# A decoder of five attention stages and two expert layers: fewer constants ahead of the start, and the last items taken in twos

## Chip, core and metric

One core of a Trainium2 chip runs the whole program. The metric is the device time of one execution in microseconds (us), the median of three runs. Time of the kernel before: 1566.12 us (1561.94 to 1567.14).

## What is computed

The input x is 32 sequences of 128 tokens with 128 features. Six blocks follow each other, each on the layer-normalised x and added to it again; cut to what matters here:

```python
x = x + attn(norm(x))              # 16 heads, causal window of 64, output bias
x = x + xattn(norm(x), ctx)        # keys and values from a context
x = x + ffn(norm(x))               # an inner attention, then 16 experts, two chosen per token
x = x + attn(norm(x))              # causal, rotary positions
x = x + xattn(norm(x), ctx, mask)  # masked keys
x = x + ffn(norm(x))               # 8 experts, two chosen per token, weighted by their softmax
```

The last step of the last block is, for each token, the sum of its two experts' output rows with two weights, added to x. That sum is the "mix" below, and its result is the output.

## The kernel before, in words

**Engines.** The program is written out by hand as one instruction stream per engine: SP (which issues nearly all transfers), TensorE (PE), ACT, VectorE (DVE) and POOL, with semaphores between them. An item is one sequence of 128 tokens. The five attention stages run item by item in a software pipeline over all engines (`attention`), in two segments; after the segments of stages 0 to 2 and of stages 3 and 4 come the expert layers (`experts`), tile by tile of 512 rows. The experts' output rows are scattered to `expert_out` in HBM, two rows per token beside each other.

**Opening.** SP issues in program order: x chunk 0 of four (`load_x`, L331, each 512 KB in rows of 512 bytes), then 13 constants (L336 to L342), then x chunks 1 to 3. Among the constants are all weights (22 matrices, 1408 KB), the masks (four of them, each repeated four times along the row, 1024 KB, into the space of `probs`), and small tables down to 4 KB. All engines begin with `start` (L318): it waits until all 13 constants have landed and until 37 setup instructions are done. VectorE does nearly all of the setup (L1186 to L1229): some memsets first, then, behind its own wait for all constants, the masks in bf16 (L1199), `steps_of` (L1201, L1204), the `shift` buffers (12 instructions on 64 partitions each, L1209 to L1213), and small tables. After setup SP issues one small transfer into `steps_of` (L346); TensorE waits for that (`ones_in`), then runs 24 matmuls on constants whose result nobody reads (`warm_up`, L491), and then the first transpose. SP's queue works in order: what SP issues for L346 stands behind the x chunks.

**End.** When the last expert tile's rows are back in HBM (`rows_are_back`, L350), SP runs a loop over 32 items (L465 to L477): `fetch` (L356) waits until the item four before is mixed, then loads the two expert rows of each token (128 KB) into one of four slots of `moved`; three items later SP waits until that item is mixed and stores it (64 KB, L473). VectorE's `mix` (L1175) waits for the item's fetch, then runs two instructions (L1178, L1181) with a wait between them, as the second reads what the first wrote.

`steps` (L240) writes the first items out, puts groups of four in a hardware loop, and writes the rest out; `item` (L254) gives the item for a step and a lag. The fetch's core is:

```python
apart(sp, (mix_done, B * l + b + 1 - len(gathered[l])))
sp.dma_start(moved[l][:, p].rearrange("p k d -> p (k d)"),
             of_token[l][bass.ds(b, 1)].rearrange("b p w -> (b p) w"))
```

Of the kernel before, what the change touches and what calls it, by code (L numbers as in the profile page):

```python
# [30 lines left out]
ALU = mybir.AluOpType  # L31
# [56 lines left out]
def build(nc, x_in, ctx_in, keymask_in, weights_in, cols_in, out_bias_in, router_in, pack0_in, pack1_in,  # L88
# [7 lines left out]
    with ExitStack() as ctx:  # L96
# [15 lines left out]
        masks = sb("masks", [128, 2, 2, S], BF16)  # L112
        steps_of = sb("steps_of", [128, 2, 64], BF16)
        zeros_bf = sb("zeros_bf", [128, 64], BF16)
        ones_bf = sb("ones_bf", [128, 512], BF16)
        row_head = sb("row_head", [128, 2 * PER])
        upper_head = sb("upper_head", [128, 2 * PER])
        quad_head = sb("quad_head", [128, PER])
# [33 lines left out]
        probs = sb("probs", [128, 2, H, S])  # L152
        masks_f32 = probs[:, 0].rearrange("p h s -> p (h s)")
        o_sb = sb("o_sb", [128, 2, 2, S])
# [39 lines left out]
        weight = sb("weight", [128, 2, B])  # L194
        moved = [sb(f"moved{l}", [128, (2, 4)[l], 2, D]) for l in range(2)]

# [8 lines left out]

        const_in, setup_done, zero_in, rows_zero_in, v_pair_zero, steps_base, key_steps_done, key_steps_in, ones_in = (sem(n) for n in "const_in setup_done zero_in rows_zero_in v_pair_zero steps_base key_steps_done key_steps_in ones_in".split())
        x_in_sem = [sem(f"x_in{c}") for c in range(4)]
# [113 lines left out]

        N_CONST, SETUP = 13, 37
        layer_of = {2: 0, 4: 1}
# [5 lines left out]
        def _(sp):  # L329
# [4 lines left out]
            load_x(0)  # L334
            for dst, src in ((ident, ident_in), (weights, weights_in), (cols, cols_in), (out_bias, out_bias_in),
                             (row_head, row_head_in), (upper_head, upper_head_in), (rope, rope_in),  # L336
                             (router, router_in), (iotas, iotas_in),
                             (lower, lower_in)):
                sp.dma_start(dst[:], src).then_inc(const_in, 16)
            sp.dma_start(carry[:, :, 0], carry_in).then_inc(const_in, 16)  # L340
            sp.dma_start(masks_f32, masks_in.rearrange("p m c -> p (m c)")).then_inc(const_in, 16)
            sp.dma_start(key_f32[:], keymask_in.rearrange("o (p f) -> (o p) f", p=128)).then_inc(const_in, 16)  # L342
            for c in range(1, 4):
                load_x(c)
            sp.wait_ge(setup_done, SETUP)
            sp.dma_start(steps_of[63:128:64, CAUSAL, :], ones_bf[0:2, 0:64]).then_inc(ones_in, 16)  # L346
# [118 lines left out]
            if stop > 5:  # L465
                def body(t, par):
                    b, _ = item(t, par, 0)
                    if b is not None:
                        fetch(1, b, par)
                    b, _ = item(t, par, 3)  # L470
                    if b is not None:
                        sp.wait_ge(mix_done, b + (B + 1))
                        sp.dma_start(out[bass.ds(b, 1)].rearrange("b t d -> t (b d)"), x_all[:, b, :]) \  # L473
                            .then_inc(written, 16)
                rows_are_back(1)
                steps(sp, 3, body)
                sp.wait_ge(written, 16 * B)  # L477
            else:
                sp.wait_ge(resid_done, B * min(stop, 5))
                if stop > 2:  # L480
                    sp.wait_ge(mix_done, B)
                sp.dma_start(out.rearrange("b t d -> t b d"), x_all[:]).then_inc(written, 16)
                sp.wait_ge(written, 16)
# [3 lines left out]
        def _(pe):  # L487
# [73 lines left out]
            def attention(segment):  # L561
                everything = B * (segment[-1] + 1)

                def body(n_, t, par):
# [48 lines left out]
                    if a is not None:  # L613
                        st, wts = STAGES[an], (lambda i: weights[:, 4 * an + i, :])
                        cross = sum(y["cross"] for y in STAGES[:an])
                        src = ctxT if st["cross"] else xT
# [113 lines left out]
        def _(act):  # L730
# [128 lines left out]
            def experts(l):  # L859
# [25 lines left out]
                steps(act, 3, body, m["tiles"], 4)  # L885

            start(act)
            for l, segment in enumerate(SEGMENTS):
# [6 lines left out]
        def _(dve):  # L895
# [238 lines left out]
            def experts(l):  # L1134
# [38 lines left out]
                steps(dve, 3, body, m["tiles"], 4)  # L1173

            def mix(l, b, p):  # L1175

                dve.wait_ge(gathered[l][p], (b // len(gathered[l]) + 1) * 16)
                dve.scalar_tensor_tensor(out=x_all[:, b, :], in0=moved[l][:, p, 0, :], scalar=weight[:, 0, bass.ds(b, 1)],  # L1178
                                         in1=x_all[:, b, :], op0=ALU.mult, op1=ALU.add).then_inc(mix_half, 1)
                dve.wait_ge(mix_half, B * l + b + 1)  # L1180
                dve.scalar_tensor_tensor(out=x_all[:, b, :], in0=moved[l][:, p, 1, :], scalar=weight[:, 1, bass.ds(b, 1)],  # L1181
                                         in1=x_all[:, b, :], op0=ALU.mult, op1=ALU.add).then_inc(mix_done, 1)


            for ap, v in ((ones_bf[:], 1.0), (negmax[:], 0.0), (zeros_bf[:], 0.0)):
                dve.memset(ap, v).then_inc(setup_done, 1)  # L1186
# [6 lines left out]
            dve.wait_ge(const_in, 16 * N_CONST)  # L1193
            each = masks_f32.rearrange("p (m c) -> p m c", m=4)
            dve.tensor_scalar(key_bf[:], key_f32[:], BIG / SCALE, -BIG / SCALE, ALU.mult, ALU.add).then_inc(key_steps_done, 1)
            halves = (slice(0, 64), slice(64, 128))
            for rows in halves:
                for half in range(2):
                    dve.tensor_copy(masks[rows, :, half, :], each[halves[half], 0:4:2, 0:S]).then_inc(setup_done, 1)  # L1199
            for rows in halves:  # L1200
# [4 lines left out]
                .then_inc(setup_done, 1)  # L1205
            for rows in halves:
                same, last = ident[rows, rows], ident[rows, rows.stop - 1:rows.stop]
                for p in range(2):
                    dve.tensor_scalar(shift[rows, p, 0].rearrange("p h (c q) -> p (h c) q", c=2),  # L1209
                                      same.unsqueeze(1).to_broadcast([64, H, 64]), -BIG, None, ALU.mult).then_inc(setup_done, 1)  # L1210
                    dve.tensor_scalar(shift[rows, p, 1, :, 0:64], last.unsqueeze(1).to_broadcast([64, H // 2, 64]),
                                      -BIG, None, ALU.mult).then_inc(setup_done, 1)
                    dve.tensor_scalar(shift[rows, p, 1, :, 64:128], same.unsqueeze(1).to_broadcast([64, H // 2, 64]),  # L1213
                                      -BIG, None, ALU.mult).then_inc(setup_done, 1)
            dve.tensor_copy(ident_bf[:], ident[:]).then_inc(setup_done, 1)
# [21 lines left out]
            if stop > 5:  # L1237

                with dve.Fori(0, B // 4) as i:
                    for u in range(4):  # L1240
                        mix(1, i * 4 + u, u)

# [188 lines left out]
```

## Time and profile before

| What | us |
|---|---|
| median of three runs | 1566.12 |
| lowest and highest run | 1561.94, 1567.14 |
| the profiled execution's own time | 1564.57 |
| its span, first to last instruction | 1562.7 |
| all constants landed | 14.2 |
| setup done, PE's first matmul | 22.9, 24.63 |
| first fetch of the end, end of the span | 1516.08, 1562.7 |

The profile is of one execution. PE, PEld, DVE, ACT and POOL are TensorE's matmuls and weight loads, VectorE, ScalarE and GpSimd; SPq is the queue processor from which SP issues transfers. A timeline row gives start, duration, engine, line, operation and tile, and in brackets the idle time before it with what ended it. The chain of waits follows the work that ended last back from the end. TensorE's clock has two levels, and a granted clock of 1.00 is 2.4 GHz, 0.50 is 1.2 GHz. Most matmuls stand under one helper's line, L489.

### The profile page before, as it was taken

The numbers are of one execution on the slowest core, as the hardware profiler recorded it, in microseconds if no ns is written. First come the engines' busy times: TensorE is split into PE (matmuls) and PEld (weight loads), VectorE is DVE, ScalarE is ACT, GpSimd is POOL, SyncE is SP. The second block draws the span as 40 slices with busy tenths as digits, with TensorE's granted clock in tenths as the row PEclk, the third lists the DMA queues.
The fourth block names the chain that finished last, engine by engine and source line by source line (L and its number), as shares of the span: only waits on it lengthen the run. The fifth ranks groups of instructions, "written<-read, shape, count | busy, mean of one in ns | idle before, by whom it ended". The sixth has DMA issues, their size and how long they took to land.

```text
span 1562.7 us, 45963 instructions
## 1 busy us (share of the span) xinstructions
PE 1285.6 (82%) x13571; PEld 789.4 (51%) x13572; DVE 963.1 (62%) x2536; ACT 845.0 (54%) x1934; POOL 787.1 (50%) x1438
## 2 busy tenths in 40 slices
PE   3999998888998888369967888889988883999950
PEld 1455555555555554247744444445555552577740
DVE  3677777777788888332216777777888884111114
ACT  1566667666776776244414555555776762544410
POOL 2444444444457777715544444334477776254540
PEclk9899999999999999679987999999999995899985
DMA  4111114444211111146620000000011110555534
GB/s 136 44 43 48 42 58 114 109 109 109 70 30 40 35 41 36 35 134 187 192 68 12 19 17 18 18 17 9 15 34 32 28 28 30 140 155 150 145 97 136
DMA packets 109603, 108.66 MB, mean 70 GB/s; under 512 B 29940, under 2 KB 87156, under 8 KB 109236
## 3 DMA queue, kind: packets, MB, share of 16 engines
q1 hardware_dynamic: 100404, 88.60, 20.7%
q0 software_dynamic: 9088, 18.70, 3.3%
q8 instruction: 55, 0.90, 0.2%
q14 instruction: 56, 0.46, 0.1%
HBM read 55.53 MB, written 50.60 MB: 68 GB/s over the span
## 4 chain that ended last, share of the span: by engine, by line
PE 50%; issue 16%; POOL 11%; DVE 9%; ACT 5%; DMA 3%; SPq 2%; POOLq 1%; DVEq 1%; ACTq 0%
PE out_bank L489 16%; PE score L489 15%; PE in_bank L489 8%; PE rowmax L489 6%; DVE negmax L920 4%; POOL expert_in L1345 4%; POOL k_masked L1317 2%; ACT probs L738 2%; POOL rstd L1290 2%; PE in_bank L587 2%; DVE prod L1014 1%; PE rowmax L705 1%; PE out_bank L647 1%; PE in_bank L593 1%; DMA moved<-expert_out 1%
## 5 line engine op out<-in xcount | busy, mean ns | idle before, releaser
L920 DVE TENSOR_REDUCE negmax<-rowmax 128x8 bf16<-128x1024 f32 x320 | 391.4, 1223 | 99.2 <-PE rowmax L489 96.4
L738 ACT ACTIVATE probs<-score 128x1024 f32<-128x1024 f32 x320 | 327.9, 1025 | 86.3 <-PE score L489 85.8
L1257 POOL DMA_INDIRECT expert_out<-rows_out,out_row x156 | 150.6, 966 | 185.8 <-issue 128.2
L1317 POOL TENSOR_TENSOR k_masked<-kT,quad_head 128x512 bf16<-128x512 f32 x160 | 166.3, 1039 | 125.3 <-ACT kT L819 120.7
L872 ACT ACTIVATE hidden<-score,pack 128x512 f32<-128x512 f32 x156 | 106.4, 687 | 149.7 <-PE score L489 148.9
L489 PE MATMUL rowmax<-k_masked,q_bf 32*128 32x512 bf16 x640 | 126.5, 389 | 72.2 <-POOL k_masked L1317 39.5
L489 PE MATMUL out_bank<-probs,v_pair 128*32 128x128 f32 x5120 | 174.8, 277 | 6.1 <-issue 2.9
L489 PE MATMUL score<-q_rows,kT 32*128 32x512 f32 x1280 | 178.0, 625 | 0.0
L1280 POOL TENSOR_SCALAR vareps<-moments 128x1 f32<-128x1 f32 (+1 forms) x174 | 40.1, 230 | 258.0 <-DVE moments L989 239.3
L1345 POOL DMA_INDIRECT expert_in<-r_x,dest x128 | 132.4, 1035 | 55.9 <-issue 55.0
L489 PEld LDWEIGHTS out_bank<-probs,v_pair 128*32 128x32 f32 x5120 | 133.4, 110 | 34.1 <-issue 22.0
L489 PE MATMUL score<-rowsT,pack 128*128 128x512 f32 x312 | 145.3, 610 | 3.6 <-issue 1.9
L489 PEld LDWEIGHTS rowmax<-k_masked,q_bf 32*128 32x128 bf16 x640 | 32.1, 91 | 205.1 <-issue 130.9
L793 ACT ACTIVATE o_sb<-out_bank 128x256 f32<-128x256 f32 x160 | 61.3, 383 | 130.4 <-PE out_bank L489 122.4
L1290 POOL TENSOR_TENSOR rstd<-vareps,neghalf 128x1 f32<-128x1 f32 (+1 forms) x174 | 106.3, 611 | 43.0 <-POOL vareps L1280 42.8
L833 ACT ACTIVATE xn<-x_all,negmr,rstd 128x128 f32 (+1 forms) x160 | 81.9, 512 | 53.3 <-POOL negmr L1294 53.3
L489 PE MATMUL in_bank<-xT,weights 128*128 128x128 f32 x640 | 102.0, 283 | 0.4 <-ACT attT L784 0.2
L1036 DVE SCALAR_TENSOR_TENSOR q_rows<-in_bank,cols,quad_head 128x512 f32<-128x512 f32 x128 | 92.6, 723 | 11.7 <-ACT q_bf L824 11.2
L489 PEld LDWEIGHTS score<-rowsT,pack 128*128 128x128 f32 x312 | 58.1, 197 | 63.6 <-issue 62.0
L489 PEld LDWEIGHTS in_bank<-xT,weights 128*128 128x128 f32 x640 | 86.8, 197 | 3.3 <-issue 1.2
L1169 DVE TENSOR_TENSOR rows_out<-in_bank,pack 128x512 f32<-128x512 f32 x20 | 13.8, 692 | 114.3 <-PE in_bank L489 114.3
L489 PE MATMUL rowmax<-masks,ident_bf 64*64 64x512 bf16 x768 | 80.6, 410 | 0.0
(171 smaller groups left out, 2432.6 us busy)
## 6 DMA issues: line engine op xcount, KB each, us to landing
expert_in<-hidden SPq DMA_DIRECT2D x32, 524.1 KB
tile_rows<-expert_in SPq DMA_DIRECT2D x55, 258.0 KB, 3.7
pack<-in_pack SPq DMA_DIRECT2D x39, 320.0 KB
pack<-in_pack SPq DMA_DIRECT2D x39, 258.0 KB, 3.1
shift<-negmaxT SPq DMA_DIRECT2D x544, 1.0 KB
expert_in<-hidden SPq DMA_DIRECT2D x32, 258.0 KB
moved<-expert_out SPq DMA_DIRECT2D x64, 128.0 KB, 2.0
ctxT<-in_ctx SPq DMA_DIRECT2D x64, 64.0 KB, 2.7
```

The lines of the kernel that those rows point to most:

```text
L489: return pe.matmul(dst, lhsT, rhs, start=first, stop=last)
L738: act.activation(probs[:, kp, 2 * PER * pair:2 * PER * pair + 2 * PER, :].rearrange("p h q -> p (h q)"), score[:, 2 * pair:2 * pair + 2, : ...
L793: act.activation(o_sb[:, fp].rearrange("p j q -> p (j q)"), out_bank[:, 0:256], ACT.Copy) \
L833: act.activation(xn[:, ep, :], x_all[:, e, :], ACT.Identity, bias=negmr[:, 1 - ep, 0:1], scale=rstd[:, 1 - ep, 0:1]).then_inc(xn_done, 1)
L872: act.activation(hidden[:, p, f, 0:R], score[:, f, 0:R], ACT.Gelu, bias=pack1[:, p, F + f:F + f + 1]).then_inc(gelu_done, 1)
L920: dve.tensor_reduce(of_pair, rowmax[:].rearrange("p b (h k) -> p b h k", k=S), X_AXIS, ALU.max, negate=True).then_inc(max_done, 1)
L1036: dve.scalar_tensor_tensor(out=q_rows[:, a4], in0=in_bank[:, Q_COLS].unsqueeze(1).to_broadcast([128, PER, S]), scalar=cols[:, COL_BQ + an: ...
L1257: pool.indirect_dma_start(out=eout[l], out_offset=bass.IndirectOffsetOnAxis(ap=out_row[:, par, r:r + 1].bitcast(U32), axis=0), in_=rows_ou ...
L1280: ins = pool.tensor_scalar(vareps[:, slot, which], moments[:, slot, which, 1], EPS, None, ALU.add)
L1290: ins = pool.tensor_tensor(rstd[:, slot, which], vareps[:, slot, which], neghalf[:, which], ALU.pow)
L1317: pool.tensor_tensor(k_masked[:, ap], kT[:, a4, :].unsqueeze(1).to_broadcast([128, PER, S]), head_of_row, ALU.mult).then_inc(k_masked_done, 1)
L1345: pool.indirect_dma_start(out=xin[layer_of[wn]], out_offset=bass.IndirectOffsetOnAxis(ap=dest[:, wp, q:q + 1].bitcast(U32), axis=0), in_=r ...
```

## The change

It has five parts. Of the masks only the two used ones, unrepeated, are loaded (128 KB). Of the weights only the four matrices of stage 0 are loaded among the constants (256 KB); the other 18 (1152 KB) follow the x chunks, and TensorE waits for them before stage 1. Four constants (`out_bias`, `rope`, `router`, `carry`) are issued from ACT's queue, `upper_head` is dropped, and the order on SP is new. ACT runs one Exp on a zeroed buffer before `start`, so that its table is loaded there. The shift buffers are written in 6 instructions of 128 partitions, from a 128x64 tile `diagonal` that one addition makes. At the end, fetch, mix and store take two items at a time, with eight slots in place of four, and the second mix instruction of both items stands behind one wait.

```diff
-        masks_f32 = probs[:, 0].rearrange("p h s -> p (h s)")
+        masks_f32 = probs[:, 0, 0:2, :]
-        moved = [sb(f"moved{l}", [128, (2, 4)[l], 2, D]) for l in range(2)]
+        moved = [sb(f"moved{l}", [128, (2, 8)[l], 2, D]) for l in range(2)]
-        N_CONST, SETUP = 13, 37
+        N_CONST, SETUP = 12, 31
 # SP, opening
             load_x(0)
-            for dst, src in ((ident, ident_in), (weights, weights_in), (cols, cols_in), (out_bias, out_bias_in),
-                             (row_head, row_head_in), (upper_head, upper_head_in), (rope, rope_in),
-                             (router, router_in), (iotas, iotas_in),
-                             (lower, lower_in)):
-                sp.dma_start(dst[:], src).then_inc(const_in, 16)
-            sp.dma_start(carry[:, :, 0], carry_in).then_inc(const_in, 16)
-            sp.dma_start(masks_f32, masks_in.rearrange("p m c -> p (m c)")).then_inc(const_in, 16)
-            sp.dma_start(key_f32[:], keymask_in.rearrange("o (p f) -> (o p) f", p=128)).then_inc(const_in, 16)
+            for dst, src in ((ident[:], ident_in), (lower[:], lower_in), (masks_f32, masks_in[:, 0:4:2, 0:S]), (iotas[:], iotas_in),
+                             (row_head[:], row_head_in), (key_f32[:], keymask_in.rearrange("o (p f) -> (o p) f", p=128)),
+                             (cols[:], cols_in), (weights[:, 0:4], weights_in[:, 0:4])):
+                sp.dma_start(dst, src).then_inc(const_in, 16)
             for c in range(1, 4):
                 load_x(c)
+            sp.dma_start(weights[:, 4:NW], weights_in[:, 4:NW]).then_inc(weights_in_sem, 16)
             sp.wait_ge(setup_done, SETUP)
 # SP, end
-                    b, _ = item(t, par, 0)
+                    b, _ = item(t, par, 0, B // 2)
                     if b is not None:
-                        fetch(1, b, par)
-                    b, _ = item(t, par, 3)
+                        apart(sp, (mix_done, 2 * b + (B + 2 - 8)))
+                        sp.dma_start(moved[1][:, 2 * par:2 * par + 2].rearrange("p b k d -> p b (k d)"),
+                                     of_token[1][bass.ts(b, 2)].rearrange("b p w -> p b w")).then_inc(gathered[1][par], 16)
+                    b, _ = item(t, par, 2, B // 2)
                     if b is not None:
-                        sp.wait_ge(mix_done, b + (B + 1))
-                        sp.dma_start(out[bass.ds(b, 1)].rearrange("b t d -> t (b d)"), x_all[:, b, :]) \
+                        sp.wait_ge(mix_done, 2 * b + (B + 2))
+                        sp.dma_start(out[bass.ts(b, 2)].rearrange("b t d -> t b d"), x_all[:, bass.ts(b, 2), :]) \
                             .then_inc(written, 16)
-                steps(sp, 3, body)
-                sp.wait_ge(written, 16 * B)
+                steps(sp, 2, body, B // 2)
+                sp.wait_ge(written, 16 * (B // 2))
 # TensorE
+                        if an == 1 and isinstance(a, int) and a == 0:
+                            pe.wait_ge(weights_in_sem, 16)
 # ACT, ahead of start
+            for dst, src in ((out_bias[:], out_bias_in), (rope[:], rope_in), (router[:], router_in), (carry[:, :, 0], carry_in)):
+                act.dma_start(dst, src).then_inc(const_in, 16)
+            act.wait_ge(warm_done, 1)
+            act.activation(rden[:, 0, :], rden[:, 1, :], ACT.Exp).then_inc(warm_done, 1)
             start(act)
 # VectorE, the end's items (called in a hardware loop of 4 turns with 4 pairs each)
+            def mix_two(j, s):
+
+                dve.wait_ge(gathered[1][s], (j // 4 + 1) * 16)
+                for k, done in ((0, mix_half), (1, mix_done)):
+                    for q in range(2):
+                        b = 2 * j + q
+                        dve.scalar_tensor_tensor(out=x_all[:, b, :], in0=moved[1][:, 2 * s + q, k, :],
+                                                 scalar=weight[:, k, bass.ds(b, 1)], in1=x_all[:, b, :],
+                                                 op0=ALU.mult, op1=ALU.add).then_inc(done, 1)
+                    if k == 0:
+                        dve.wait_ge(mix_half, 2 * j + (B + 2))
 # VectorE, setup
+            dve.memset(rden[:, 1, :], 0.0).then_inc(warm_done, 1)
-                    dve.tensor_copy(masks[rows, :, half, :], each[halves[half], 0:4:2, 0:S]).then_inc(setup_done, 1)
+                    dve.tensor_copy(masks[rows, :, half, :], masks_f32[halves[half]]).then_inc(setup_done, 1)
-            for rows in halves:
-                same, last = ident[rows, rows], ident[rows, rows.stop - 1:rows.stop]
-                for p in range(2):
-                    dve.tensor_scalar(shift[rows, p, 0].rearrange("p h (c q) -> p (h c) q", c=2),
-                                      same.unsqueeze(1).to_broadcast([64, H, 64]), -BIG, None, ALU.mult).then_inc(setup_done, 1)
...
+            dve.tensor_tensor(diagonal[:], ident[:, 0:64], ident[:, 64:128], ALU.add).then_inc(diagonal_done, 1)
+            dve.wait_ge(diagonal_done, 1)
+            for p in range(2):
+                dve.tensor_scalar(shift[:, p, 0].rearrange("p h (c q) -> p (h c) q", c=2),
+                                  diagonal[:].unsqueeze(1).to_broadcast([128, H, 64]), -BIG, None, ALU.mult).then_inc(setup_done, 1)
...
```

## Rows read from the trace of the kernel before

**Rows 1.** The page's first lines: span; busy time, share, instructions of the engines.

```profile
span 1562.7 us, 45963 instructions
PE 1285.6 (82%) x13571; PEld 789.4 (51%) x13572; DVE 963.1 (62%) x2536; ACT 845.0 (54%) x1934; POOL 787.1 (50%) x1438
```

**Rows 2.** The chain of waits, from 0 to 80 us: start, us, what.

```profile
22.93 1.56 DMA steps_of<-ones_bf
...
24.63 8.11 PE rowmax L489 x24
32.74 0.12 PE in_bank L587
```

**Rows 3.** The timeline of the opening, VectorE: start, us, engine, line, operation.

```profile
14.23 0.18 DVE L1195 TENSOR_SCALAR key_bf<-key_f 128x32 bf16<-128x32 f32 x1 [9.15 <-DMA key_f<-in_keymask]
...
16.19 0.68 DVE L1209 TENSOR_SCALAR shift<-ident 64x1024 bf16<-64x1024 f32 x1
...
18.84 0.69 DVE L1209 TENSOR_SCALAR shift<-ident 64x1024 bf16<-64x1024 f32 x1
...
21.66 0.15 DVE L1216 TENSOR_TENSOR quad_head<-row_head 128x4 f32<-128x4 f32 x1
...
22.61 0.29 DVE L1228 SCALAR_TENSOR_TENSOR token_ids<-iotas,first_ids 128x32 f32<-128x32 f32 x2
```

**Rows 4.** Transfer rate from 0 to 60 us, in 40 slices of 1.5 us.

```profile
GB/s 0 85 387 439 398 324 353 404 296 296 290 241 18 0 0 0 6 0 0 0 0 0 0 0 0 0 0 0 7 2 175 1 12 2 175 1 1 2 32 146
```

**Rows 5.** SP's transfer issues, 0 to 30 us: start, us, engine, line.

```profile
1.81 0.42 SPq L339 DMA_DIRECT2D weights<-in_weights  x1
2.28 0.43 SPq L339 DMA_DIRECT2D cols<-in_cols  x1
...
8.03 5.79 SPq L331 DMA_DIRECT2D x_all<-in_x  x3
```

**Rows 6.** Transfers from 0 to 60 us: count, KB each, median us to landing.

```profile
x_all<-in_x SPq DMA_DIRECT2D x4, 512.0 KB, 8.4
...
cols<-in_cols SPq DMA_DIRECT2D x1, 10.5 KB, 6.7
```

**Rows 7.** The timeline of the warm-up, ACT and PE's weight loads.

```profile
26.91 0.49 ACT L833 ACTIVATE xn<-x_all,negmr,rstd 128x128 f32<-128x128 f32 x1
...
30.13 2.11 PEld L489 LDWEIGHTS rowmax<-ones_bf,ident_bf 128*128 128x128 bf16 x10 [0.28 <-issue]
```

**Rows 8.** Stretches: us, PE, PEld, DVE, ACT, POOL busy, granted clock, DMA.

```profile
34.00:36.00 2.00, 0.31 (x4) 0.12 (x2) 0.95 (x2) 1.03 (x4) 1.30 (x2) 1.00 0.00 0
48.00:50.00 2.00, 2.00 (x14) 0.29 (x6) 0.54 (x3) 0.70 (x1) 0.79 (x2) 0.50 0.05 10
```

**Rows 9.** The timeline of the end, SP and VectorE.

```profile
1516.08 1.77 SPq L359 DMA_DIRECT2D moved<-expert_out  x4
1518.31 0.35 DVE L1178 SCALAR_TENSOR_TENSOR x_all<-moved,weight,x_all 128x128 f32 x1 [10.60 <-DMA moved<-expert_out]
1518.82 0.35 DVE L1181 SCALAR_TENSOR_TENSOR x_all<-moved,weight,x_all 128x128 f32 x1 [0.17 <-DVE x_all L1178]
...
1519.95 0.35 DVE L1178 SCALAR_TENSOR_TENSOR x_all<-moved,weight,x_all 128x128 f32 x1
1519.97 0.34 SPq L359 DMA_DIRECT2D moved<-expert_out  x1
...
1557.58 0.34 SPq L359 DMA_DIRECT2D moved<-expert_out  x1
```

**Rows 10.** Transfers from 1515 to 1563 us: queue's share of 16 engines; landings.

```profile
q1 hardware_dynamic: 9216, 6.30, 45.8%
moved<-expert_out SPq DMA_DIRECT2D x32, 128.0 KB, 2.0
out<-x_all SPq DMA_DIRECT2D x32, 64.0 KB, 1.7
```

**Rows 11.** The page's transfer issues: count, KB each, median us to landing.

```profile
tile_rows<-expert_in SPq DMA_DIRECT2D x55, 258.0 KB, 3.7
```

More of the change, by code:

```diff
@@ L113, in build @@
         steps_of = sb("steps_of", [128, 2, 64], BF16)
+        diagonal = sb("diagonal", [128, 64])
         zeros_bf = sb("zeros_bf", [128, 64], BF16)
@@ L116, in build @@
         row_head = sb("row_head", [128, 2 * PER])
-        upper_head = sb("upper_head", [128, 2 * PER])
         quad_head = sb("quad_head", [128, PER])
@@ L203, in build @@
         rows_out = sb("rows_out", [128, 2, 4, D])
-        const_in, setup_done, zero_in, rows_zero_in, v_pair_zero, steps_base, key_steps_done, key_steps_in, ones_in = (sem(n) for n in "const_in setup_done zero_in rows_zero_in v_pair_zero steps_base key_steps_done key_steps_in ones_in".split())
+        const_in, setup_done, zero_in, rows_zero_in, v_pair_zero, steps_base, key_steps_done, key_steps_in, ones_in, weights_in_sem, warm_done, diagonal_done = (sem(n) for n in "const_in setup_done zero_in rows_zero_in v_pair_zero steps_base key_steps_done key_steps_in ones_in weights_in_sem warm_done diagonal_done".split())
         x_in_sem = [sem(f"x_in{c}") for c in range(4)]
@@ L1193, in _ @@
             dve.wait_ge(const_in, 16 * N_CONST)
-            each = masks_f32.rearrange("p (m c) -> p m c", m=4)
             dve.tensor_scalar(key_bf[:], key_f32[:], BIG / SCALE, -BIG / SCALE, ALU.mult, ALU.add).then_inc(key_steps_done, 1)
@@ L1205, in _ @@
                 .then_inc(setup_done, 1)
-            for rows in halves:
-                same, last = ident[rows, rows], ident[rows, rows.stop - 1:rows.stop]
-                for p in range(2):
-                    dve.tensor_scalar(shift[rows, p, 0].rearrange("p h (c q) -> p (h c) q", c=2),
-                                      same.unsqueeze(1).to_broadcast([64, H, 64]), -BIG, None, ALU.mult).then_inc(setup_done, 1)
[L1211 to L1214, printed above, removed]
+            dve.tensor_tensor(diagonal[:], ident[:, 0:64], ident[:, 64:128], ALU.add).then_inc(diagonal_done, 1)
[3 more added lines that the diff above has]
+                                  diagonal[:].unsqueeze(1).to_broadcast([128, H, 64]), -BIG, None, ALU.mult).then_inc(setup_done, 1)
+                dve.tensor_scalar(shift[:, p, 1, :, 0:64], diagonal[:, 63:64].unsqueeze(1).to_broadcast([128, H // 2, 64]),
+                                  -BIG, None, ALU.mult).then_inc(setup_done, 1)
+                dve.tensor_scalar(shift[:, p, 1, :, 64:128], diagonal[:].unsqueeze(1).to_broadcast([128, H // 2, 64]),
+                                  -BIG, None, ALU.mult).then_inc(setup_done, 1)
             dve.tensor_copy(ident_bf[:], ident[:]).then_inc(setup_done, 1)
@@ L1237, in _ @@
             if stop > 5:
-                with dve.Fori(0, B // 4) as i:
+                with dve.Fori(0, B // 8) as i:
                     for u in range(4):
-                        mix(1, i * 4 + u, u)
+                        mix_two(i * 4 + u, u)
         @block.gpsimd
```

## The prediction

> **What bounds the kernel now.** The page's first lines give the span and the busy times [rows 1]: PE is busy 82% of the span, so most of the 1562.7 us cannot be touched by an edit that leaves the stages alone, and the change leaves them alone. It touches the first 25 us and the last 47, in both of which PE stands still, so I read these two stretches and not the averages.
>
> The opening, in the chain of waits [rows 2]: the first link is the small steps_of transfer at 22.93, then the warm-up matmuls from 24.63, and only at 32.74 the first transpose. The reader is to see that whatever ends the setup earlier moves everything behind it. VectorE's timeline [rows 3] splits the 22.93: VectorE waits for constants until 14.23 (named there: the last one, key_f), then runs setup instructions with hardly a gap until 22.9. The transfer rates by slice of 1.5 us [rows 4] show that the constants wait for bytes: from 3 us on the rate is 324 to 439 GB/s, without a hole, until 12 us.
>
> The end, in the last stretch's timeline [rows 9]: the first fetch is issued at 1516.08, the last instruction's data has landed at 1562.7: 46.6 us for 32 items. Fetches come from SP at 1519.97 and 1557.58 with 27 intervals between them, 1.39 us each. VectorE needs less: it starts items 0.82 us apart when their data is there (1518.31 to 1519.95, two items). The transfers need less too: 45.8% of 16 engines [rows 10]. So SP is the bound: per item two issues of 0.35 with their waits and address arithmetic, and 0.7 from an issue to the next one.
>
> **The opening, step by step.** Constants and the first x chunk are 3636 KB of 1024 bytes before (3.72 million bytes), and 1585 KB after (1.62 million): 1152 KB of weights, 896 KB of masks and upper_head's 4 leave. Summing the slices, 1.62 million bytes have moved at 6.6 us and 3.72 million at 12.5; the last landing came at 14.2, 1.7 later. So I put the constants' landing at 6.6 + 1.7 = 8.3 us, 5.9 earlier. Bounds: not before the bytes have moved, 6.6; and not after SP's ninth issue (the third is at 1.81, one follows each 0.47 [rows 5], so 4.6) lands as slowly as cols did in the burst, 6.7 us [rows 6], that is 11.3. I stay with 8.3, as it comes from bytes and most of the 6.7 was queueing behind them.
>
> Four issues go to ACT's queue. The slices show a byte bound, so I count nothing for the second queue: SP's issues end at 5 us, before the bytes have moved. The Trainium skill, in DMA: Bandwidth & Descriptors, section Issuing engines are not separate DMA queues, says that transfers from several engines share the same 16 DMA engines and that a second issuer saves issue time alone. By that rule this part could give four issues of 0.47, 1.9 us, at the very most, and the sum below would be 24.4; by the rows it gives nothing, and the sum is 22.5. No run here shows it alone.
>
> VectorE's setup: 12 shift instructions become 6 of the same free size. The first six take from 16.19 to 18.84, 2.65 us [rows 3], so another 2.65 leave. Added are one 128x64 add, its wait, and the masks read in another place (same shapes). The add lies between the 128x4 one (0.15) and a shift instruction (0.68); with a wait of about 0.15 I take 0.35, at most 0.8. So setup shrinks by 2.3 us, from 8.7 to 6.4, and ends at 14.7 in place of 22.9.
>
> Then SP issues steps_of, which PE waits for. **The queue is the catch:** in front of it stand now three x chunks (1.57 million bytes) and the other weights (1.18 million). Before, SP stood 5.79 us in the three x issues [rows 5], so it is through at about 5 + 6 = 11, not late. The bytes: from 6.6, x at 296 GB/s (slices 9 to 11, when x ran) takes 5.3, weights at about 400 take 2.9, together until 14.8. That is the moment when setup ends. So the queue costs nothing to 0.3, but it also caps this part: constants that land earlier than 8.3 give no more. With 1.7 from steps_of's issue to the first matmul (22.93 to 24.63), PE starts at 16.7 in place of 24.63: **7.9 us less**, between 4.9 (constants at 11.3) and 8.3.
>
> Edits with no price. ACT's table load lies before the first xn, which ends at 27.4 [rows 7], while PE warms up until 32.74; so it was hidden by 5 us, and moving it gives nothing. ACT's four issues, 1.9 us, and the early Exp come ahead of `start`, where ACT only waits; should they end behind the setup, they would still have those 5 us. The wait for the other weights stands before stage 1's first projection, some 200 us after they land. VectorE's new memset (0.1) comes before the constants are in.
>
> **The end, step by step.** Per pair of items SP issues as much as it did per item, so it could run 16 pairs at 1.39 us. VectorE needs for a pair two items' 1.64 less one wait (0.17 [rows 9]): 1.47. The transfers, 6.3 million bytes at 45.8% of 46.7 us, need 21.4 us, 1.34 per pair. All three are close, so the latency decides. SP issues fetch t+1 after pair t-2 is mixed and stored: out issue and fetch issue 0.7, landing L, VectorE's wake-up about 0.15, mix 1.47. This is a loop over three pairs: (2.32 + L) / 3 per pair. L was 2.0 for 128 KB [rows 10]. For 256 KB I add 128 KB at the engines' full rate (6.3 million bytes in 21.4 us, 0.45) and half of the doubled store ahead of it, 0.2: L = 2.7. Nearest rows for its bounds: the 128 KB fetch itself (2.0), and the 258 KB tile_rows load amid other traffic (3.7 [rows 11]). With 2.7 a pair takes 1.67 us. First pair mixed 2.7 + 0.15 + 1.47 = 4.3 after the first fetch, the sixteenth 5 x 5.02 = 25.1 later, then the last store: 0.45 and 1.7 [rows 10], with twice the bytes 1.9; loop turns some 0.3. Sum 32.0 in place of 46.6: **14.6 us less**. With L = 2.0, VectorE's 1.47 binds: 3.6 + 15 x 1.47 + 2.4 = 28.0, 18.6 less. With L = 3.7: 5.3 + 30.1 + 2.6 = 38.0, 8.6 less.
>
> **Sum.** 7.9 + 14.6 = 22.5 us. The profiled execution took 1564.57 (span 1562.7), so it would be 1542.1; from the median of the three runs, 1566.12, it would be 1543.6. I take 1543.
>
> **Rivals.**
> 1. *The pairs' landing takes most of the tail's gain.* L is 3.7 or more because stores and fetches now fill one queue. For it: 45.8% of the engines over 46.6 us is 67% over 32. Against: tile_rows' 3.7 came amid weight loads. 8.6 + 7.9 = 16.5: 1548 to 1550.
> 2. *The opening is held by the queue.* Weights and x fall behind their rates, and steps_of lands late. For it: 2.75 million bytes stand ahead of it with 0 us to spare. At the lowest rate of that stretch, 241 GB/s, they end at 18.0, PE starts near 19.7, 4.9 less: 1546.
> 3. *The clock falls otherwise.* Of the warm-up's 24 matmuls the last ten loads stand 0.21 us apart and the 14 before them 0.42 [rows 2, 7], which is 1.2 and 2.4 GHz for 512 columns; later, after a stretch with PE busy 0.31 of 2 us, the granted clock is 0.50 until 50 us [rows 8]. Where the rise and the fall lie may shift with PE's start: warm-up between 24 x 0.21 = 5.1 and 24 x 0.42 = 10.1, in place of 8.1, and a change of that size, of either sign, in the slow stretch. I take 3 us either way: 1540 or 1546. The Trainium skill, in TensorE: Matmul & The Clock Gate, section What's actually happening, says the gate's observation is free-running and does not restart with a kernel; by it an earlier start alone can move the rise. One execution here cannot show it.
> 4. *Slower: the bigger fetch queues.* Place: SP's loop at the end. Price: the x loads, 512 KB in short rows under load, took 8.4 us to land [rows 6]; with L = 8.4 three pairs take 10.7, the end 10.0 + 53.6 + 2.4 = 66.0, 19.4 more, less the opening's 7.9: 1577. It decides from 6 L + 15.6 = 54.5, L = 6.5 on. Against: the 128 KB fetches land in 2.0 with the engines half busy.
> 5. *One part does nothing.* If the 512-byte mask rows or the small constants set the landing, and not bytes, only setup's 2.3 and the end's 14.6 stay: 1549.
>
> **How the numbers follow.** Chances: forecast 0.60, rival 1 0.16, rival 2 0.09, rival 3 0.07, rival 4 0.02, rival 5 0.05, none of these 0.01. Low end: both best bounds, 8.3 + 18.6 = 26.9, from 1564.57 give 1537.7; with rival 3's gain 1535. High end: worst bounds, 4.9 + 8.6 = 13.5, from the median 1552.6, with a run's spread (1561.94 to 1567.14) 1554. That holds all but rival 4 and unlucky sums. 0.3% of 1566 is 4.7 us, about what a measurement of this kernel can tell from no change; only rival 4, or a tail without gain beside rival 5, falls short of it: faster 0.95, same 0.03, slower 0.02.
>
> **What would show it.** The changed profile should show key_bf near 8.3 and not 14.2; three shift rows twice; steps_of issued near 14.7, PE's first matmul near 16.7 and the first transpose 8 us behind it; no idle PE before stage 1 with the weights as releaser; at the end fetches 1.6 to 1.7 us apart, VectorE idle some 0.2 a pair with the fetch as releaser, and 32 us from first fetch to end. steps_of landing over 2 us after its issue would mean rival 2; fetch landings over 3.5, rival 1. The middle should be the same to some 3 us; another duration there would make the forecast wrong however its steps come out.

## The result and the profile after

The changed kernel takes 1545.76 us (1544.85 to 1546.83, four runs) against 1565.08 of the kernel before in the same runs: a ratio of 0.988, with a 95% interval of 0.986 to 0.990. It is 1.2% faster, 19.3 us by the medians; 1543 with a range of 1535 to 1554 was forecast. Two executions, one of the kernel before beside e5 to e8 (1627.05 us) and one of e12 (1598.48 us), ran at a granted clock of 0.89, where the others show 0.92 to 0.95, and are left out of the medians below. The two profiled spans differ by 17.7 us, and they can be taken apart.

The page's first lines of the changed kernel answer to [rows 1]; the busy times of PE are the same to 1 us, so no work has left, only waiting.

```profile
span 1545.0 us, 45789 instructions
PE 1284.6 (83%) x13571; PEld 789.1 (51%) x13572; DVE 958.9 (62%) x2532; ACT 846.7 (55%) x1935; POOL 789.2 (51%) x1438
```

The opening's timeline of the changed kernel (SP, VectorE, PE and ACT; start, us, engine, line) answers to [rows 3, 5, 7] and to the chain in [rows 2].

```profile
5.32 0.43 SPq L338 DMA_DIRECT2D weights<-in_weights  x1
5.79 2.83 SPq L331 DMA_DIRECT2D x_all<-in_x  x3
8.67 1.88 SPq L341 DMA_DIRECT2D weights<-in_weights  x1
8.85 0.18 DVE L1212 TENSOR_SCALAR key_bf<-key_f 128x32 bf16<-128x32 f32 x1 [3.74 <-DMA weights<-in_weights]
...
10.81 0.22 DVE L1223 TENSOR_TENSOR diagonal<-ident 128x64 f32<-128x64 f32 x1
11.06 0.69 DVE L1226 TENSOR_SCALAR shift<-diagonal 128x1024 bf16<-128x1024 f32 x1
...
13.62 0.22 DVE L1232 CAST ident_bf<-ident 128x128 bf16<-128x128 f32 x1
...
15.02 0.65 SPq L343 DMA_DIRECT2D steps_of<-ones_bf  x1
...
17.05 8.15 PE L488 MATMUL rowmax<-ones_bf,ident_bf 128*128 128x512 bf16 x24 [17.05 <-DMA steps_of<-ones_bf]
...
17.72 0.49 ACT L834 ACTIVATE xn<-x_all,negmr,rstd 128x128 f32<-128x128 f32 x1 [13.24 <-POOL negmr L1311]
...
25.04 0.27 PE L586 MATMUL in_bank<-ident,xn 128*128 128x128 f32 x1
```

The constants are in at 8.85 in place of 14.23, and the last of them is now the weights of stage 0. Setup takes 6.17 us (8.85 to 15.02) in place of 8.70. From the issue of steps_of to PE's first matmul it is 2.03 in place of 1.70. PE starts 7.58 us earlier. xn ends at 18.2 and is then waited for by nobody for 6.8 us, since PE still warms up.

The transfer rate of the changed kernel from 0 to 60 us, in 40 slices of 1.5 us, answers to [rows 4]:

```profile
GB/s 0 100 302 340 252 314 299 297 340 414 258 6 0 0 0 0 0 0 0 0 0 0 0 7 2 177 0 12 2 174 3 1 2 39 139 18 2 182 0 1
```

Summed up, 1.62 million bytes have moved at 7.9 us, and what stands ahead of steps_of is through at a little over 16 us, about 1 us after steps_of was issued.

The end's timeline of the changed kernel answers to [rows 9], and its transfers to [rows 10]; the second fence is the transfer view from 1500 us on (count, KB each, median us to landing).

```profile
1510.03 1.71 SPq L467 DMA_DIRECT2D moved<-expert_out  x3
1512.92 0.61 DVE L1186 SCALAR_TENSOR_TENSOR x_all<-moved,weight,x_all 128x128 f32 x2 [11.31 <-DMA moved<-expert_out]
...
1515.28 0.38 SPq L467 DMA_DIRECT2D moved<-expert_out  x1
...
1522.88 0.61 DVE L1186 SCALAR_TENSOR_TENSOR x_all<-moved,weight,x_all 128x128 f32 x2 [0.15 <-DVE x_all L1186]
1523.69 0.39 SPq L472 DMA_DIRECT2D out<-x_all  x1
1524.33 0.61 DVE L1186 SCALAR_TENSOR_TENSOR x_all<-moved,weight,x_all 128x128 f32 x2 [0.84 <-DMA moved<-expert_out]
1524.44 0.38 SPq L467 DMA_DIRECT2D moved<-expert_out  x1
...
1537.78 0.40 SPq L467 DMA_DIRECT2D moved<-expert_out  x1
```

```profile
moved<-expert_out SPq DMA_DIRECT2D x16, 256.0 KB, 3.2
out<-x_all SPq DMA_DIRECT2D x16, 128.0 KB, 2.5
```

From the first fetch to the end of the span it is 35.0 us in place of 46.6, 11.6 less. Fetches come 1.88 us apart (1515.28 to 1537.78, 12 intervals). VectorE still waits for the fetch in 14 of the 16 pairs, as in the row at 1524.33; a fetch now takes 3.2 us to land. And a fetch follows the end of a mix by about 1 us: the pair mixed at 1523.49 (1522.88 + 0.61) is stored at 1523.69, and the next fetch is issued at 1524.44.

So 7.6 + 11.6 = 19.2 us came from the two ends, and the profiled spans show 17.7: between PE's first matmul and the first fetch of the end the changed kernel's profiled execution is 1.5 us longer (1493.0 against 1491.5). Ten of the experiments below give this stretch again with the same work in it.

### The profile page after: what moved, and what is told of

It reads as the page before. It is cut to its first block and busy times, and to the rows that moved or that the text cites. A ratio compares the mean times of both kernels' runs of the same rounds, so it can differ in the third digit from the quotient of the medians.

```text
span 1545.0 us, 45789 instructions
## 1 busy us (share of the span) xinstructions
PE 1284.6 (83%) x13571; PEld 789.1 (51%) x13572; DVE 958.9 (62%) x2532; ACT 846.7 (55%) x1935; POOL 789.2 (51%) x1438
```

## The experiments

The times of e1 to e4 stand beside 1563.1 us of the kernel before in the same runs, those of e5 to e8 beside 1564.7, those of e9 to e12 beside 1563.9. Ratios are to the kernel before, each to the one in its own runs; differences between kernels of different groups are the less certain for that.

**e1, the opening alone; e2, the end alone.** e1 is the changed kernel with SP's last loop, `mix` and the four slots as before; e2 is the kernel before with the pairs.

```diff
 # e1, against the changed kernel
-                steps(sp, 2, body, B // 2)
+                steps(sp, 3, body)
-                with dve.Fori(0, B // 8) as i:
+                with dve.Fori(0, B // 4) as i:
...
 # e2, against the kernel before
-                steps(sp, 3, body)
+                steps(sp, 2, body, B // 2)
-                with dve.Fori(0, B // 4) as i:
+                with dve.Fori(0, B // 8) as i:
...
```

> The opening as changed, the end as before (items one by one, four slots). Theory, the parts add: constants land near 8.9 us, PE's first matmul comes at 17.0, and from the first fetch to the span's end it is again 46.6 us; the time falls by 7.6 us, to 0.995 of before. Rival, the opening's gain is given back later: the first matmul comes at 17.0 but the time falls by less than 5 us, because some later stretch is longer.

> The opening as before, the end in pairs. Theory, the parts add: PE's first matmul at 24.6, and 35 us from first fetch to end in place of 46.6; the time falls by 11.6 us, to 0.9926 of before. Rival: the stretch between the two ends is longer because of the pairs' buffers, and less than 10 us come.

e1: 1556.36 us, 0.9951 (0.9934 to 0.9968); first matmul at 17.0, and 46.4 us from first fetch to end. e2: 1550.20 us, 0.9915 (0.9898 to 0.9932); first matmul at 24.6, and 33.6 us. The parts add: 6.7 and 12.9 by the medians, 19.6 together, against 19.3 for the whole change. e2's end is 1.4 us shorter than that of the changed kernel, with the same code; its fetches landed in 2.9 us, not 3.2. The changed kernel and the six others that end as it does (e2, e6 to e10) take 33.6 to 35.5 us from the first fetch to the end of the span, with landings of 2.9 to 3.2 us.

**e3, stores one pair later; e4, stores from ACT.** Both let a fetch wait for the pair four back.

```diff
 # e3
-                    b, _ = item(t, par, 2, B // 2)
+                    b, _ = item(t, par, 3, B // 2)
-                steps(sp, 2, body, B // 2)
+                steps(sp, 3, body, B // 2)
 # e4: the store leaves SP's loop (which becomes steps(sp, 0, body, B // 2)); ACT, after its last segment:
+                    b, _ = item(t, par, 0, B // 2)
...
+                        act.wait_ge(mix_done, 2 * b + (B + 2))
+                        act.dma_start(out[bass.ts(b, 2)].rearrange("b t d -> t b d"), x_all[:, bass.ts(b, 2), :])
...
+                steps(act, 0, store, B // 2)
```

> The changed kernel, with SP storing pair t-3 in place of t-2 behind fetch t, so that a fetch waits for the pair four back, not three. Theory, the latency of a loop over three pairs sets the pace (0.7 + landing 3.2 + 0.15 + mix 1.3, over 3, 1.8 us a pair): with four pairs it is 1.35 to 1.5 us a pair, the end takes 28 to 30 us in place of 35, the time falls by 5 to 7 us from the changed kernel. Rival, the transfer engines set the pace: the landing grows from 3.2 to over 4.5 us as more is in flight, the pace stays at 1.8 to 1.9, the end at 34 to 35.

> The changed kernel, with the stores issued from ACT's queue and SP only fetching; a fetch waits for the pair four back and for no store. Theory, latency: the loop over four pairs is 0.4 + 3.2 + 0.15 + 1.3, 1.3 us a pair, where VectorE's 1.3 binds as well; the end takes 26 to 29 us. Rival, the transfer engines set the pace: 6.3 million bytes at the 290 GB/s that the kernel before showed at full share are 21.4 us, so that cannot bind above 1.34 a pair unless the rate falls; if the pace stays at 1.8 or more with landings over 4.5 us, the rate has fallen.

e3: 1540.11 us, 0.9846 (0.9824 to 0.9868), the end 30.2 us. e4: 1536.25 us, 0.9821 (0.9800 to 0.9843), the end 27.3 us. Both decide for the latency theory, though the landings did grow, to 3.6 and 3.7. e4 lies within what was expected of it; e3 lies a little above, with an end of 30.2 us in place of 28 to 30 and fetches 1.60 us apart (1513.91 to 1531.51, 11 intervals) in place of 1.35 to 1.5. The transfers of e4 from 1500 us on, and two rows of its end's timeline:

```profile
q1 hardware_dynamic: 4352, 4.20, 21.9%
q10 hardware_dynamic: 4352, 2.10, 10.9%
...
moved<-expert_out SPq DMA_DIRECT2D x16, 256.0 KB, 3.7
out<-x_all ACTq DMA_DIRECT2D x16, 128.0 KB, 3.7
```

```profile
1510.37 0.61 DVE L1189 SCALAR_TENSOR_TENSOR x_all<-moved,weight,x_all 128x128 f32 x2 [11.46 <-DMA moved<-expert_out]
...
1531.72 0.61 DVE L1189 SCALAR_TENSOR_TENSOR x_all<-moved,weight,x_all 128x128 f32 x2 [0.15 <-DVE x_all L1189]
```

16 pairs in 22.0 us (1510.37 to 1532.33) are 1.37 each: VectorE is now the bound, and of the 16 pairs it waits for a fetch three times. So in the changed kernel neither the transfers nor VectorE set the pace; a loop over three pairs did.

**e5, small stores.**

```diff
-                        sp.dma_start(out[bass.ts(b, 2)].rearrange("b t d -> t b d"), x_all[:, bass.ts(b, 2), :]) \
+                        sp.dma_start(out[bass.ts(b, 2), 0:1, :].rearrange("b t d -> t b d"), x_all[0:1, bass.ts(b, 2), :]) \
```

> The changed kernel; at the end each store writes one token of the pair in place of 128 (the other tokens' outputs are left unwritten), with the same issues and waits. Theory, the fetch lands late because the store of 128 KB stands ahead of it and runs beside it: the landing falls from 3.2 to 2.5 to 2.7 us, the pace from 1.9 to (0.7 + 2.6 + 0.15 + 1.3) / 3 = 1.6 us a pair. Rival, 256 KB alone take 3.2: landing and pace stay within 0.2.

The landing fell as the theory said, the pace did not: fetches stayed 1.89 us apart, the end took 34.7 us. The transfer view and the end's timeline of e5:

```profile
moved<-expert_out SPq DMA_DIRECT2D x16, 256.0 KB, 2.6
```

```profile
1521.79 0.39 SPq L467 DMA_DIRECT2D moved<-expert_out  x1
...
1522.51 0.69 SPq L472 DMA_DIRECT2D out<-x_all  x1
...
1523.58 0.39 SPq L467 DMA_DIRECT2D moved<-expert_out  x1
```

A store of one partition holds SP 0.69 us in place of 0.39, and the next fetch follows 1.07 us after its start in place of 0.75; SP's own round is 1.79 us here, and that takes the place of the landing. As a test of the pace e5 failed, because the edit changed a second thing; what it does show is a landing of 2.6 us, against 2.9 to 3.2 in the seven kernels with whole stores: 0.3 to 0.6 us of it come from the stores' bytes.

**e6, one queue; e7, all weights; e9, all masks.** Each undoes one part of the constants' change.

```diff
 # e6: ACT issues nothing; SP's list ends with
+                             (out_bias[:], out_bias_in), (rope[:], rope_in), (router[:], router_in), (carry[:, :, 0], carry_in)):
...
 # e7
-                             (cols[:], cols_in), (weights[:, 0:4], weights_in[:, 0:4])):
+                             (cols[:], cols_in), (weights[:], weights_in)):
...
 # e9
-        masks_f32 = probs[:, 0, 0:2, :]
+        masks_f32 = probs[:, 0].rearrange("p h s -> p (h s)")
...
```

> The changed kernel with all 12 constants issued by SP, the four that ACT issued last among them. Theory, bytes set the landing: VectorE's key_bf stays within 0.4 us of 8.85. Rival, issue sets it: the last issue comes 1.9 us later, and key_bf comes at 9.8 to 10.8.

> The changed kernel with all 22 weights among the constants. Theory, bytes set the landing: 1152 KB at 400 to 440 GB/s, key_bf 2.7 to 3.0 us later, at 11.5 to 11.9, PE's first matmul at 19.4 to 20.0. Rival, the small and 512-byte rows set it: key_bf within 1 us of 8.85.

> The changed kernel with all 1024 KB of masks loaded, in the new place in the order, before the small constants. Theory, bytes set the landing: 896 KB at 400 to 440 GB/s, key_bf 2.1 to 2.3 us later than 8.85, at 10.9 to 11.2. Rival, the 512-byte rows of the cut masks cost as much as the whole rows: key_bf within 0.7 us of 8.85.

Of each, VectorE's first row behind the constants and PE's first matmul in the opening's timeline; e6, e7, e9:

```profile
9.70 0.18 DVE L1211 TENSOR_SCALAR key_bf<-key_f 128x32 bf16<-128x32 f32 x1 [4.58 <-DMA carry<-in_carry]
...
18.35 7.85 PE L489 MATMUL rowmax<-ones_bf,ident_bf 128*128 128x512 bf16 x24 [18.35 <-DMA steps_of<-ones_bf]
```

```profile
11.71 0.18 DVE L1209 TENSOR_SCALAR key_bf<-key_f 128x32 bf16<-128x32 f32 x1 [6.60 <-DMA weights<-in_weights]
...
19.62 7.37 PE L487 MATMUL rowmax<-ones_bf,ident_bf 128*128 128x512 bf16 x24 [19.62 <-DMA steps_of<-ones_bf]
```

```profile
11.40 0.18 DVE L1212 TENSOR_SCALAR key_bf<-key_f 128x32 bf16<-128x32 f32 x1 [6.29 <-DMA weights<-in_weights]
```

The weights are worth 2.86 us of landing, as their bytes say; the masks 2.55, some 0.3 more than forecast; rival 5 of the prediction is out. The second queue is worth 0.85 us, between the two expectations and nearer to the rival, by which issue sets the landing: with one queue the last constant, carry, is issued behind the weights and ends the wait. In the eight kernels whose constants load as in the changed one (the changed one itself, e1, e3 to e5, e8, e10, e12) this row starts between 8.70 and 9.18, so the 0.85 may be 0.5 to 1.0. The transfer rate of e6 in slices of 1.5 us shows the place:

```profile
GB/s 0 101 331 136 227 293 183 327 297 320 439 269 1 0 0 0 0 0 0 0 0 0 0 0 8 2 176 0 13 2 176 1 2 150 28 7 12 146 37 1
```

From 4.5 to 6 us it falls to 136 GB/s (340 in the changed kernel from 4.5 us on), while SP is still issuing constants, the last at 6.98. PE's first matmul is even 1.3 us later: the x chunks and the other weights then come later too, and from the issue of steps_of to that matmul it is 2.47 us. The Trainium skill, in DMA: Bandwidth & Descriptors, section Issuing engines are not separate DMA queues, states that a second issuer saves issue time and nothing else; four issues of 0.47 are 1.9 us at most, and the trace agrees with 0.85. The times of e6 (1545.2), e7 (1549.0) and e9 (1547.6) are single runs; e6's lies within the changed kernel's runs, those of e7 and e9 2.2 and 0.8 us above the highest of them, and one run each settles no more than that.

**e10, the other weights behind steps_of.**

```diff
-            sp.dma_start(weights[:, 4:NW], weights_in[:, 4:NW]).then_inc(weights_in_sem, 16)
             sp.wait_ge(setup_done, SETUP)
...
             sp.dma_start(key_steps.rearrange("o (p f) -> (o p) f", p=128), key_bf[:]).then_inc(key_steps_in, 16)
+            sp.dma_start(weights[:, 4:NW], weights_in[:, 4:NW]).then_inc(weights_in_sem, 16)
```

> The changed kernel with the 18 other weights issued by SP behind steps_of and key_steps, not ahead of them. Theory, steps_of landed 0.3 us late behind those weights: from its issue to PE's first matmul 1.70 to 1.75 us as before the change, not 2.03, and the weights land long before stage 1. Rival, it is the x chunks it waits behind: 1.95 to 2.1 us.

```profile
15.31 0.65 SPq L342 DMA_DIRECT2D steps_of<-ones_bf  x1
...
16.41 0.43 SPq L345 DMA_DIRECT2D weights<-in_weights  x1
...
17.02 6.71 PE L488 MATMUL rowmax<-ones_bf,ident_bf 128*128 128x512 bf16 x24 [17.02 <-DMA steps_of<-ones_bf]
```

In its opening, from issue to first matmul it is 1.71 again (1.74 in e7, where nothing stands between x and steps_of either). e1, e3, e4 and e5, which open as the changed kernel does, show 2.09, 2.00, 1.79 and 2.07. So the other weights cost 0.1 to 0.4 us by standing in front. Time 1545.2 us, one run: so little cannot be seen in it.

**e8, the warm-up early.** The last link of the opening, 8.15 us of matmuls that nobody reads, needs only a tile of ones.

```diff
+            pe.wait_ge(ones_ready, 1)
+            for _ in range(60):
+                mm(rowmax[:, 1, :], ones_bf[:, 0:128], ones_bf[:])
             start(pe)
             pe.wait_ge(ones_in, 16)
...
```

> The changed kernel with the warm-up ahead of the wait for the constants: 60 matmuls on the tile of ones from 1.5 us on in place of 24 behind the setup. Theory, the warm-up's 8.15 us are the last link of the opening and need nothing of the setup: the first xT comes at 18.4 to 19.0 in place of 25.35, bound by xn at 18.2, and the time falls by 6 to 7 us from the changed kernel. Rival, the clock: the granted clock falls to 0.50 before the pipeline is full and stays there longer, and 2 us or less come.

1542.27 us, 0.9859 (0.9841 to 0.9877): 3.5 us under the changed kernel by the medians, between theory and rival, and the two intervals overlap. The first xT, which is the first item as PE's first transpose leaves it, comes at 18.67, 6.7 us earlier, as expected; the third comes at 30.00 against 35.38, 5.4 earlier, but the twelfth is 6.0 earlier again. ACT's rows of the first and the twelfth xT, the changed kernel first, then e8:

```profile
25.35 0.28 ACT L773 ACTIVATE xT<-in_bank 128x128 f32<-128x128 f32 x1 [7.14 <-PE in_bank L586]
...
89.86 0.28 ACT L773 ACTIVATE xT<-in_bank 128x128 f32<-128x128 f32 x1 [0.16 <-PE in_bank L592]
```

```profile
18.67 0.28 ACT L778 ACTIVATE xT<-in_bank 128x128 f32<-128x128 f32 x1 [0.48 <-PE in_bank L587]
...
83.83 0.28 ACT L778 ACTIVATE xT<-in_bank 128x128 f32<-128x128 f32 x1 [0.16 <-PE in_bank L593]
```

So 0.7 of the 6.7 us are lost over the first twelve items, and there the clock differs. Busy time by stretch (us, PE, PEld, DVE, ACT, POOL busy, granted clock, DMA share, GB/s), the changed kernel first, then e8:

```profile
25.00:30.00 5.00, 2.58 (x16) 1.46 (x15) 2.05 (x4) 1.85 (x6) 2.25 (x4) 0.96 0.00 0
30.00:35.00 5.00, 3.66 (x19) 1.62 (x18) 2.63 (x6) 1.29 (x4) 1.72 (x3) 0.50 0.00 0
35.00:40.00 5.00, 4.49 (x29) 2.66 (x33) 2.69 (x5) 1.57 (x5) 2.52 (x5) 0.50 0.16 56
40.00:45.00 5.00, 4.63 (x31) 1.73 (x29) 2.23 (x4) 2.31 (x4) 1.06 (x3) 0.67 0.17 57
```

```profile
15.00:20.00 5.00, 2.70 (x12) 1.58 (x11) 0.90 (x4) 0.94 (x3) 2.34 (x6) 0.88 0.18 72
20.00:25.00 5.00, 2.94 (x14) 1.51 (x13) 2.36 (x4) 1.40 (x5) 2.78 (x6) 0.50 0.00 0
25.00:30.00 5.00, 3.63 (x18) 1.30 (x16) 2.69 (x6) 1.29 (x4) 1.46 (x3) 0.50 0.01 2
30.00:35.00 5.00, 4.53 (x28) 2.74 (x32) 2.69 (x4) 1.57 (x5) 2.50 (x5) 0.50 0.17 57
35.00:40.00 5.00, 4.35 (x43) 1.96 (x39) 2.72 (x5) 3.17 (x7) 1.51 (x4) 0.91 0.15 54
```

In both the granted clock falls to 0.50 (1.2 of 2.4 GHz) towards the end of the stretch in which the warm-up has ended and PE has only the first items' work (2.58 us busy in the changed kernel, 2.70 in e8), and it rises again behind a stretch with 4.49 and 4.53. Worked out from the means of these stretches, it is at 0.50 from 29.6 to 43.3 us in the changed kernel, 13.7 us, and from 18.8 to 35.9 in e8, 17.1 us; in e12 below, which warms up as early, it is 17.1 again. With the early warm-up it fell sooner after the first xT, so the second item already ran slow: from the first to the third xT it is 11.33 us against 10.03 (10.63 in e12, and 10.62 in e1, which warms up late). The other 2.5 us between the 6.0 and the 3.5 of the medians lie in later stretches, within their scatter: from the twelfth xT to the first fetch of the end it is 1420.2 us in the changed kernel, 1421.8 in e8 and 1418.8 in e12.

**e11, items one by one, stores from ACT.** The kernel before with nothing else changed: the store leaves SP's loop for ACT's queue, as in e4 but for single items.

> The kernel before, its items still one by one, with only the stores moved to ACT's queue. Theory, SP's issues bound the end of the kernel before at 1.39 us an item: SP now needs 0.7, VectorE 0.82, the loop over four items (0.4 + 2.1 + 0.15 + 0.85) / 4 = 0.88; the end takes 30 to 33 us in place of 46.6, the time falls by 13 to 16 us. Rival, the transfers bound it: the end stays above 40 us, with landings over 3 us.

1551.37 us, 0.9919 (0.9905 to 0.9934), 12.5 us less than before in place of 13 to 16; the end 33.7 us, 0.7 us above what was expected of it; fetches land in 2.4 us. That is the same gain as that of the pairs alone (e2, 0.9915), with half the size of transfer: what bound the end of the kernel before was SP's two issues per item, and pairs and a second issuer take it away equally well.

**e12, together.** e4, e8 and e10 in one kernel.

> The changed kernel with the three moves together: warm-up of 60 matmuls ahead of the wait for the constants, the other weights behind steps_of, stores from ACT's queue at the end. Theory, they add: 7.7 (the end 27.3 in place of 35) and 3.5 (the early warm-up, after what the clock takes back), 11 us under the changed kernel, 1533 to 1536. Rival, the opening's part is lost in the clock: 1537 or more, as with the stores alone.

1532.88 us, 0.9807 (0.9794 to 0.9820): 12.9 us under the changed kernel, 31 under the one before, 0.1 below the theory's range. Against e4 alone (1536.25) it is 3.4 us by the medians, but the two intervals overlap.

## Why the prediction was right, and where it was off

The forecast's mechanism held at both ends, and 22.5 us were forecast for 17.7 between the profiles and 19.3 between the medians.

**The constants' landing**, forecast from bytes at 8.3: measured 8.85, and e7 and e9 show that the bytes count in full. That it came so near is in part luck: with the changed kernel's own rates, which from 3 us to the landing are lower than those of [rows 4], 1.62 million bytes have moved at 7.9 and not at 6.6, and the landing came 0.95 behind and not 1.7. The step that failed in part is "I count nothing for the second queue": it was worth 0.85 us at the landing (e6), 0.5 to 1.0 with the scatter of that row. The sum took the landing from bytes alone, with SP's issues ended long before; in the run SP's last constant is issued at 5.32, and it is the one that ends the wait.

**Setup**, forecast 6.4: measured 6.17. The add and its wait cost 0.25 (10.81 to 11.06), not 0.35.

**The queue in front of steps_of**, "nothing to 0.3": 0.33, and rival 2 was right about the place and not about the size; e10 takes it away. The bytes in front were through at a little over 16 us, not at 14.8. PE's first matmul, forecast at 16.7, came at 17.05: 7.6 us in place of 7.9.

**ACT's table**: the cover of 5 us was there, and is 6.8 us now. Only with e8's early warm-up is xn the last to arrive.

**The end**, forecast 32.0, measured 35.0, is the term that was mis-sized. L was 3.2 (2.9 to 3.1 in the six others with this end), not 2.7: 0.3 to 0.6 of it are the stores' bytes (e5, 2.6 without them), where the sum had counted half of a store's doubling, 0.2. SP's turn from a finished mix to the next fetch was about 1.0 (1523.49 to 1524.44), and more where its loop turns, in place of the 0.7 between two issues, because the store waits for the mix first. VectorE's pair was 1.3, not 1.47. With these, (1.0 + 3.2 + 0.15 + 1.3) / 3 = 1.88, the measured pace; with the L of the six others it gives 1.78 to 1.85, where 1.78 to 1.86 were measured. The form of the loop was right, and e3 and e4 show it: with four pairs in the loop the pace falls although the landings get longer. Rival 1 named the right quantity; its 3.7 was reached only in e4 and e12.

**The rest**: the stretch from PE's first matmul to the first fetch of the end was 1491.5 before and 1493.0 after. In e1 to e7, e9, e10 and e11, whose work in it is the same, it took between 1489.9 (e2) and 1492.4 (e5). The changed kernel's profiled execution has the longest of all, 1.5 us that the change did not cause as far as these runs show. They sit in the first expert layer: from its first to its last rowsT 117.1 us before, 118.6 after, and 116.4 (e12) to 118.1 (e3, e9) in the experiments.

**Rival 3**, the clock: the 24 warm-up matmuls took 8.11 before and 8.15 after, but 6.71 to 7.97 in the others with the same instructions, so the rise of their clock moves their time by up to 1.4 us without any edit to them. The Trainium skill, in TensorE: Matmul & The Clock Gate, section What's actually happening, says that the gate's observation runs free of the kernel's start; this spread agrees with it. It did not decide the result. Two readings of the prediction are off without consequence: this rival names the clocks in the wrong order (the loads 0.42 us apart are at 1.2 GHz, the ten 0.21 apart at 2.4), and the 45.8% of [rows 10] are of a window of 48 us, so the transfers of the end need 22.0 us and not 21.4.

## What to carry to other kernels

Where one queue issues two transfers per small item with waits between them, count the issues per item: doubling the item or moving one of the two to an idle engine's queue gave the same 13 us here. After that the pace is a loop, (turn + landing + work) / items in flight, so look next at what the fetch waits behind, not at the bandwidth. At the start of a kernel bytes ahead of the first use cost their full time (e7, e9), and work that needs none of them, such as a warm-up, should not stand behind them.

## What the runs showed of the hardware

- A store of one partition held SP's queue processor mostly 0.66 to 0.70 us, one of 128 partitions with 128 times the bytes 0.39 (e5, after).
- SP stands in its own issues when much is outstanding: three x chunks took it 5.79 us before, 2.83 after, and the 1152 KB of weights behind them 1.88, where most issues take 0.43; issued late, with nothing in front, the same weights took 0.43 (e10).
- Two 128x128 VectorE instructions of 0.35 us each without a wait between them take 0.61 together.
- The same 24 matmuls took 6.71 to 8.15 us from one execution to the next: their loads stand 0.42 to 0.43 us apart at first and 0.21 later, and the step comes after 8 loads in e10 and after 15 in the changed kernel. The column of the granted clock says 1.00 in all of this time.
- After the warm-up, with PE busy about half of the time, the granted clock fell to 0.50: for 13.7 us in the changed kernel, for 17.1 in e8 and e12, whose warm-up ended earlier.
